# A four-layer graph network on one core: how the running sums of the edges are carried from group to group

## The diff under test

The function that scans a group gets a parameter `carried`, which is true unless the call says otherwise. With it, and in all groups but the first, one `scalar_tensor_tensor` adds the last row of the group before, times `same` of the group's first edge, to the group's first row, for all 64 features at once; the 64 scans then start from the constant 0.0. Stage 4 calls with `carried` false: there the scans keep the start value that they read per partition. `step` is an operation followed by a wait for its end.

```diff
-            def scan(rows, g, ready=False):
+            def scan(rows, g, ready=False, carried=True):
 
                 settle()
+                if g > 0 and carried:
+                    step(v.scalar_tensor_tensor(rows[0:P, g * GC, :], rows[0:P, g * GC - 1, :], same[:, g * GC:g * GC + 1],
+                                                rows[0:P, g * GC, :], ALU.mult, ALU.add))
                 for f in range(D):
-                    before = rows[0:P, g * GC - 1, f:f + 1] if g > 0 else 0.0
+                    before = 0.0 if g == 0 or carried else rows[0:P, g * GC - 1, f:f + 1]
                     last = v.tensor_tensor_scan(rows[0:P, g * GC:(g + 1) * GC, f], same[:, g * GC:(g + 1) * GC],
                                                 rows[0:P, g * GC:(g + 1) * GC, f], before, ALU.mult, ALU.add)
                 step(last)
...
                 messages(g)
                 if g > 0:
                     final_rows(g - 1)
-                scan(Xs, g)
+                scan(Xs, g, False, False)
                 both(dve, s_gx, 16 * HALF * (4 * G + g + 1))
-                scan(Y, g, True)
+                scan(Y, g, True, False)
```

## What the kernel has to compute

```python
edge_index = jnp.stack([src, dst])
h = jnp.maximum(_layernorm(x, axis=-1), 0.0)
x = x + _L0_gnn_ref(h, edge_index, ...)   # agg = segment_sum(xw[row] * norm[:, None], col)
h = jnp.maximum(_layernorm(x, axis=-1), 0.0)
x = x + _L1_gnn_ref(h, edge_attr_64, ...) # agg = segment_sum(h[src] + edge_feat, dst); 2-layer MLP
h = jnp.maximum(_layernorm(x, axis=-1), 0.0)
x = x + _L2_gnn_ref(h, ...)               # agg = segment_sum(h[src], dst) / max(deg, 1)
h = jnp.maximum(_layernorm(x, axis=-1), 0.0)
x = x + _L3_gnn_ref(h, ...)               # attention: segment_sum(alpha * h[src], dst);
                                          # two hops of segment_sum(h[src], dst) / deg
```

## The kernel as it stood

| | |
|---|---|
| median of 3 runs | 2540.92 us (2539.03 to 2544.02) |
| the profiled execution | 2518.99 us, its span 2517.3 us |
| VectorE (DVE) | busy 1817.6 us, 72% of the span |
| GpSimd (POOL) | busy 1562.2 us, 62% |
| TensorE (PE) | busy 1254.9 us, 50% |
| ScalarE (ACT) | busy 918.2 us, 36% |
| scans on `Y`, line 1677 | 1600, busy 302.8 us, 1.2 us idle before them |
| scans on `Xs` (stage 4), same line | 320, busy 60.4 us |
| the chain that ended last | DVE 32%, POOL 20%, PE 20%, issue 11%, ACT 11%, DMA 5% |

### Profiler output for the unedited kernel

How to read it: one execution, slowest core, us unless ns; L and a number is a source line. 1 busy time by engine, 2 the same in 40 slices (tenths; PEclk the granted TensorE clock), 3 DMA queues, 4 the chain that set the end, 5 groups by cost and what they waited for, 6 DMA issues and landing times.

```text
span 2517.3 us, 26749 instructions
## 1 busy us (share of the span) xinstructions
PE 1254.9 (50%) x6540; PEld 983.6 (39%) x6540; DVE 1817.6 (72%) x7324; ACT 918.2 (36%) x2569; POOL 1562.2 (62%) x1451
## 2 busy tenths in 40 slices
PE   1374564645532666756245554667641355555520
PEld 0364453434421444534234453556531243233320
DVE  3688979879773888864657754888878545999960
ACT  0375543635412344324234434566621354000100
POOL 2777867777007877404777607877306777357776
PEclk9865877978866777666677785666655677777765
DMA  3411232332215133323122212232221221101110
GB/s 82 120 26 26 52 90 55 79 91 57 71 42 141 38 79 79 77 57 75 29 47 47 46 42 63 59 79 65 71 57 26 55 56 39 40 13 40 40 41 19
DMA packets 76077, 145.30 MB, mean 58 GB/s; under 512 B 43080, under 2 KB 53243, under 8 KB 67059
## 3 DMA queue, kind: packets, MB, share of 16 engines
q1 hardware_dynamic: 30801, 118.87, 19.0%
q0 software_dynamic: 45136, 24.90, 4.6%
HBM read 106.61 MB, written 64.65 MB: 68 GB/s over the span
## 4 chain that ended last, share of the span: by engine, by line
DVE 32%; POOL 20%; PE 20%; issue 11%; ACT 11%; DMA 5%; SPq 1%; DVEq 0%; ACTq 0%; POOLq 0%
DVE Y L1677 8%; POOL out L598 7%; POOL Xs L591 7%; DVE st L1553 5%; ACT dbuf L1054 5%; PE psT L727 5%; DMA din<-in_x 3%; POOL Xs L595 3%; DVE dbuf L1583 2%; PE psM L771 2%; ACT HT L1035 2%; POOL xdg L595 2%; ACT Y L1054 2%; DVE dbuf L1586 1%; PE psM L790 1%
## 5 line engine op out<-in xcount | busy, mean ns | idle before, releaser
L591 POOL DMA_INDIRECT Xs<-xt,rep_i x600 | 676.5, 1127 | 481.3 <-DMA xt<-bx 299.2
L1035 ACT ACTIVATE HT<-psT 128x500 f32<-128x500 f32 (+1 forms) x456 | 260.3, 576 | 791.7 <-PE psT L727 791.5
L727 PE MATMUL psT<-ident,dbuf 125*128 125x125 f32 x800 | 166.0, 359 | 359.5 <-DVE dbuf L1586 278.9
L591 POOL DMA_INDIRECT Y<-gt,rep_i x200 | 212.2, 1061 | 166.6 <-DMA gt<-bs 105.9
L1677 DVE TENSOR_TENSOR_SCAN Y<-same,Y 125x40 f32<-125x40 f32 x1600 | 302.8, 270 | 1.2
L727 PEld LDWEIGHTS psT<-ident,dbuf 125*128 125x128 f32 x800 | 123.0, 188 | 421.9 <-DVE dbuf L1586 266.6
L595 POOL DMA_INDIRECT Xs<-in_x,src_i x200 | 226.5, 1133 | 60.8 <-issue 60.8
L1046 ACT ACTIVATE sm<-sm,epsc 125x32 f32<-125x32 f32 (+2 forms) x88 | 28.1, 320 | 449.3 <-DVE sm L1560 449.3
L598 POOL DMA_INDIRECT out<-xdg,sct_i x120 | 132.2, 1102 | 87.7 <-DVE mcol L1291 51.4
L749 PE MATMUL psO<-BW,HT 128*125 128x128 f32 x1000 | 160.4, 314 | 25.1 <-ACT HT L1035 24.7
L749 PEld LDWEIGHTS psO<-BW,HT 128*125 128x125 f32 x1000 | 156.3, 226 | 37.8 <-ACT HT L1035 32.8
(11 more groups left out here) (442 smaller groups left out, 3381.0 us busy)
## 6 DMA issues: line engine op xcount, KB each, us to landing
din<-in_x SPq DMA_DIRECT2D x25, 960.0 KB
out<-dbuf SPq DMA_DIRECT2D x50, 480.0 KB
xdg<-xt SPq DMA_DIRECT2D x16, 1200.0 KB
xt<-xdg SPq DMA_DIRECT2D x11, 1200.0 KB
Xs<-xt,rep_i POOLq DMA_INDIRECT x600
ea_s<-in_edge_attr SPq DMA_DIRECT2D x1, 6250.0 KB, 22.9
Y<-ea_s SPq DMA_DIRECT2D x5, 1200.0 KB
gt<-tmpA SPq DMA_DIRECT2D x5, 1200.0 KB
```

The costliest lines, as they stand in the source:

```text
L591: nc.gpsimd.indirect_dma_start(dst, None, table, bass.IndirectOffsetOnAxis(ap=index[:, t:t + 1], axis=0), bounds_check=highest[rows], oob_ ...
L727: last = nc.tensor.transpose(bank[:, q * P:(q + 1) * P], pairs(src, col + 2 * q), ident[0:P, 0:P])
L1035: nc.scalar.activation(HT[:, k % 2, 0:n * P], psT[k % 2][:, 0:n * P], ACT.Copy).then_inc(s_ht, 1)
```

## Expected

VectorE was taken to carry most work around the scans in stages 0 to 3. 12 times 3.4 plus 2.4 us gave 43 us, less 2 us for surfacing waits: 2500 us, range 2488 to 2516 us.

## Timing with the edit

The edit saved 1.0% of the run time.

The kernel after the change took 2506.48 us in the median of 4 runs (2498.14 to 2527.17), the one before 2542.47 us (2539.03 to 2547.51). The ratio is 0.9898, with a 95% interval of 0.9851 to 0.9944: faster by some 26 us, where 41 us had been forecast. The medians lie 36 us apart; at an equal mean clock of TensorE the two kernels are 20 us apart, as the experiments tell. In a second timing, beside other kernels, the same change came out at 0.9889 (0.9842 to 0.9936). The profiled execution took 2499.13 us; the profiled one of before took 2518.99 us. Two executions of the experiments, 4015.12 us of the kernel before and 2758.36 us of the change in stage 2 alone, lie far above all others and are left out of every ratio and mean.

What follows compares the result with a forecast made beforehand.

Steps and rivals of the forecast that it cites:

- The scans get 3.65 us shorter a group, because of the start operand: Later groups of stages 0 to 3: 64 scans fall from 12.84 to 9.19 us once they start from constant zero.
- The added operation costs 0.25 us: One scalar_tensor_tensor of 125x64 per later group, on the scans' path with a wait behind it, estimated at 0.25 us.
- Stages 1 and 3 give 3.4 us for each of the four later groups, 13.6 us a stage: In stages 1 and 3 all four later groups' scans stand in the chain, making 8 times 3.4 us.
- Stage 0 gives 9.2 us, as its second group is worth nothing and of its third only 2.39 us count: Stage 0's second and third groups run against GpSimd's gathers, 2.39 us outlasting tmpB's; fourth and fifth count in full.
- Stage 2 gives 6.8 us: In stage 2 a wait for the Xs gather follows the second and third groups; only the last two count, 3.4 us each.

## Review

### Why the prediction was right in direction and too high in size

The main cause of the outcome: scans that start from the constant zero run back to back in 9.1 us in place of 12.8 us, and that is worth about 35 us in stages 0, 1 and 3 (34 us at an equal clock, with the old scans put back in stage 2 alone); but while they run they hold up GpSimd's gathers, and in stage 2, which waits for the gathers, this costs 17 us. With the change made in stage 2 alone that stage took 370.5 us in place of 353.1 us and the kernel was slower than before, at a ratio of 1.0063 (1.0016 to 1.0111). With the old scans put back in stage 2 alone it took 352.5 us, and the kernel stood at 0.9818.

- **The scans get 3.65 us shorter a group, because of the start operand: right.** They took 9.1 to 9.2 us after the change. With the added operation kept, and the zero read per partition, they took 12.79 us again, so it is the operand and not the value.
- **The added operation costs 0.25 us: right.** It took 0.28 us. With it alone, and the zero read per partition, the kernel stood at 2535.4 us where the one before stood at 2535.6 us (means of 17 and 29 executions, brought to an equal mean granted clock of TensorE).
- **Stages 1 and 3 give 3.4 us for each of the four later groups, 13.6 us a stage: nearly in stage 3, and in stage 1 right for a group but not to be read from the whole.** Stage 3 gave 12.9 us; it took 373.1 to 373.2 us in the three profiles with constant-start scans without waits between them, and 385.5 to 386.7 us in the four with a start value per partition. Stage 1 gave 10.3 us in the two profiles, but took 400.1, 410.3 and 422.1 us in three profiles with the new scans, run without waits, and 410.4 to 424.6 us in four with the old. The spread goes with the granted clock of TensorE. From the scans of one later group to those of the next, the kernel before took 64.3 us at a clock of 0.76 and 75.5 us at 0.61; with the new scans it was 60.8 us at 0.75 to 0.86 and 72.2 us at 0.61 to 0.67. That is 3.4 us less at either clock, but one or two groups of a profile take the longer time. In stages 1 and 3 VectorE waits for no gather of `Xs`, and gathers of up to 9.14 us brought no such wait.
- **Stage 0 gives 9.2 us, as its second group is worth nothing and of its third only 2.39 us count: a misreading.** It gave 11.6 us. The distances between the scans of neighbouring later groups were 107.6, 107.4 and 104.3 us before and 105.1, 103.8 and 102.2 us after. The gather of `tmpB`, which ends before 2.39 us of the third group's scans in the chain, fetches target rows for the fourth group; the third one did not wait for it, as its 64 scans ran without a gap and the next operation of VectorE, at 504.74, reads `xdg`. So all four later groups counted, and not two and a part.
- **Stage 2 gives 6.8 us: the step that failed.** The prediction took the gathers as a fixed load, against which VectorE's gain either counts or is absorbed. The change lengthened them: the gathers of stage 2 took from 1135.9 to 1435.8 us, 299.9 us in all, and 279.9 us before. VectorE's waits for them grew from 33.8 to 63.5 us, and the stage from 353.1 to 369.8 us. That is 23.5 us off the forecast of this stage, more than the whole miss: 41 us had been forecast, the ratio gives 26 us, and at an equal granted clock it is 20 us. The 6 us between the two go with the somewhat higher mean clock of the timed executions after the change (0.717 against 0.713). That the two profiles also differ by 19.8 us is partly luck: the profiled execution of the kernel before, 2518.99 us at 0.717, lies 13 us under what its other executions give for that clock.
- **The trace of the kernel before had the sign of it.** Beside the scans of the first groups, which already started from the constant, stood gathers as long as the scans: in stage 1 the scans ran from 846.44 for 9.09 us, and GpSimd's timeline of the kernel before has

```profile
847.58 8.82 POOL L591 DMA_INDIRECT Xs<-xt,rep_i  x1 [0.30 <-issue]
```

while no gather beside a later group's scans took over 3.1 us. The prediction read both kinds of groups on VectorE and only looked for what the operand did there.

That it is the unbroken run of constant-start scans that holds GpSimd shows in the kernel with a wait after every eighth scan: in a group of stage 2 VectorE's 64 scans took 10.16 us, the gathers 0.99 to 1.18 us beside them, stage 2 took 340.0 us, and the kernel 2486.54 us, at a ratio of 0.9771 (0.9718 to 0.9824). Whether the closer spacing (144 against 200 ns) or the constant operand itself is what holds the gathers no run separates, as the two always come together.

The Trainium skill, page SBUF — State Buffer, section "Who interferes with whom", says that VectorE and GpSimd share a pair of ports as an exclusive lock, that an instruction of VectorE in a 2-port mode, or one of GpSimd, takes the pair for its whole length while the other engine fully blocks, and that an instruction of VectorE with two SBUF inputs contends with a GpSimd instruction that reads SBUF. It also infers that a `tensor_tensor` does not hold up the generation of descriptors for a DMA. The traces bear out that there is contention: beside the 2.82 us of the multiplication into `tmpA`, a `tensor_tensor` with both inputs in SBUF, an indirect DMA takes 2.56 us in place of 1.00 us. They go against the inference, and the measurement decides. For the scans the hold went beyond one instruction (144 ns): it lasted to the end of the 64. And the scans with a start value per partition, which have two SBUF inputs as well, held a gather up by less than 0.1 us (1.08 to 1.09 us against 1.00 us). Whether the hold is at a port, and at which, no run here shows.

### What to carry to other kernels

A faster operation on VectorE can slow GpSimd: when a chain of short instructions gets denser or takes another form, look at the length of single gathers beside it, in the same trace, before counting the gain, and ask stage by stage which of the two engines is waited for. A few short waits in the chain can cost 1 us and give back 8 us of gathers. The name that the chain of waits gives for a wait is to be checked against the buffer that the waiting operation reads.

### What the runs showed of the hardware that was not expected

- A run of 64 `tensor_tensor_scan` of 125x40 from a constant start issues one every 144 ns, and an indirect DMA of GpSimd beside it lasts 8.1 to 9.4 us in place of 1.0 us, though each scan is short. It is not the first one that is held: in the kernel before, with scans from 1235.25 to 1244.37, the gather issued at 1235.66 still took 1.00 us, and the next, at 1236.96, took 8.27 us. With a start value per partition there is one every 200 ns, and the gathers go on at 1.08 us. Seven waits in 64 scans (10.16 in place of 9.09 us) let the gathers through.
- A start value that is always the same zero costs as much as one that the group before has left (12.79 and 12.81 us).
- Executions of one kernel spread over more than 30 us with the mean granted clock: 2558 us at 0.704 to 2523 us at 0.719 for the kernel before. A change of 1% needed ten and more executions. The length of stage 2 (352.5 to 353.6 us in four profiles with the old form there, 369.8 to 371.2 us in three with the new) told the kernels apart with one profile each, but that of stage 1, which goes with the clock, did not (400.1 to 424.6 us).
